# Two-block Flamingo model on one core: a new instruction order in the mLSTM stage, and matmuls without a reader beside it

## The chip, the cores and the metric

One core of one Trainium2 chip runs the whole program, all in fp32. The metric is the device time of one execution in microseconds (us). The engines are called by their names in the profile: PE is TensorE, DVE VectorE, ACT ScalarE, POOL GpSimd, SP SyncE (here only an issuer of DMAs).

## The reference

Two layers over x (4 batches x 256 tokens x 256 features) with a context of the same shape. Each has a mixer and an FFN, both behind a layer norm and added to x with a gain tanh(g):

```python
# layer 0, mixer: mLSTM, 16 heads of 16 features; q is the normalised x, k = v = context
log_f = log_sigmoid(fg); F = cumsum(log_f)            # gates ig, fg: [q, k, v] @ W + b
log_D = F[s] - F[t] + ig[t] for t <= s, else -inf
D = exp(log_D - max_t log_D)
C = (q @ k.T) / 4 * D
h = C / (max(|sum_t C|, exp(-max_t log_D)) + EPS) @ v
x += tanh(g) * (h - mean(h)) * rsqrt(var(h) + EPS) * ln_scale      # mean, var over a head's 16
# layer 0, FFN: 256 -> 1024 -> 256
x += tanh(g) * gelu(clip(round(h1 / 0.1), -32768, 32767) * 0.1) @ W2.T,  h1 = LN(x) @ W1.T
# layer 1, mixer: attention with RMS norms and rotary embedding (sin, cos of position * frequency)
# layer 1, FFN: 8 experts, each token goes to one
```

## The kernel before

Blocks follow each other with a barrier between them: inside a block each engine runs its own queue in the order written, and the next block starts when all queues of the last are done. First come loads and a layer norm (`layernorm_transposed`), then `mlstm_rows`, which turns the gates into rows for all batches: a chain of small instructions on VectorE and ScalarE. At its end SyncE moves rows (`flat_rows`) and then, at L262 to L267, issues eight transfers that spread rows of `ex` into `scr`.

The stage in question is `mlstm_and_ffn`. Its function `steps` runs `body(k, heads, ffn, rest)` for k = 0 to 5 on each engine, written out: `heads` (k < 4) is the mLSTM of batch k, `ffn` the second half of the mLSTM and the FFN's layer norm and up projection of batch k-1, `rest` the down projection of batch k-2, its sum into X and the next layer norm. A batch's heads are four units u = 0..3 (two blocks of 128 queries x two halves of 8 heads). A unit goes through

- TensorE `decay` (exponents into PSUM, L795), ScalarE `exponential` (into E), POOL `mask` (upper triangle to zero, L487);
- TensorE `scores` (L807), VectorE `product` (C = scores * E, L658), TensorE `values` (L835; for units 2 and 3 also L839, the state carried from block 0), ScalarE `copy_pv`, TensorE `back` (a transpose, L847), ScalarE `copy_num`.

PSUM holds one unit of scores and one of decays: scores(u+1) waits for product(u), decay(u+1) for the exp of u. E and C have two buffers. Then `normaliser`, ScalarE's `square`, `variance`, and 1/sqrt of the variance on POOL as two powers (`rsqrt_heads`, L482); `add_heads` adds the result to X, `ln_stats`, `rsqrt_ln`, `ln_normalise` (POOL, L471), `turn` and `copy_ln` make the transposed layer norm. The FFN: `up` in four quarters, `round_up` (ScalarE), `clip` (VectorE), `scale_up` (POOL), `gelu` (ScalarE), then `down` in 16 products, spread between the units of a later step.

Step 0 also computes the angles of the rotary embedding on VectorE (`angles`, L724 to L747) with scratch in the tile `a`, and their sine on ScalarE (L597). The order on ScalarE matters for tables too: exp, gelu and sin each need a table load when the last function was another.

Of the kernel before, what the change touches and what calls it, by code (L numbers as in the profile page):

```python
# [17 lines left out]
I32 = mybir.dt.int32  # L18
# [4 lines left out]
P = 128  # L23
B = 4
# [31 lines left out]
ROUND = 12582912.0  # L56
PI_CLAMP = 3.1415925
# [172 lines left out]
def mlstm_rows(nc, zps, gates_done, gate_b, sel, const, cols, ex, Gr, Mr, eR, scr, Qm, lnT, sums, ctx, ident, loads, ready):  # L230
    m_in, scr_in, q_ready = ready
    with ExitStack() as st:
# [24 lines left out]
        with nc.Block() as block:  # L257
            @block.sync
            def _(sp):
                sp.wait_ge(first_rows, 1)  # L260
                for blk in range(TPB):
                    flat_rows(sp, eR, Mr, 0, blk, m_in)  # L262
                sp.wait_ge(ex_done, 1)
                for b in range(B):
                    for hh in range(2):
                        src = ex[32 * b + HALF * hh:32 * b + HALF * hh + HALF, 3, :]
                        sp.dma_start(scr[:, b, hh, :], src.unsqueeze(1).to_broadcast([HALF, M_DH, P])  # L267
                                     ).then_inc(scr_in, 16)

            @block.tensor  # L270
            def _(pe):
                pe.wait_ge(ex_done, 1)
# [73 lines left out]

def flat_rows(sp, eR, Mr, b, blk, m_in):
# [12 lines left out]
def mlstm_and_ffn(nc, X, lnT, ctx, ctxT, num, Qm, V1, sums, cols, scr, Gr, Mr, eR, scale_row, const, ident, w1, w2, gains,  # L360
# [7 lines left out]
    TAIL = 9  # L368
    m_in, scr_in, q_ready = ready
    with ExitStack() as st:  # L370
# [13 lines left out]
        rs = m.sb("b_rs", [P, ROWS])  # L384
        fac = m.sb("b_fac", [P, ROWS])
# [12 lines left out]
        half_a = FC // 2  # L398
        ang = a[:, 0:half_a, :].rearrange("p f s -> p (f s)").rearrange("p (t r) -> p t r", r=ROT)
        turns = a[:, half_a:FC, :].rearrange("p f s -> p (f s)").rearrange("p (t r) -> p t r", r=ROT)  # L400
# [24 lines left out]
        var_done = m.sem("b_var_done")  # L425
        hve_done = m.sem("b_hve_done")
        rs_done = m.sem("b_rs_done")
# [20 lines left out]
        with nc.Block() as block:  # L448
            @block.sync
            def _(sp):  # L450
                load_attention(sp)
                for b in range(1, B):
                    for blk in range(TPB):
# [4 lines left out]
            def _(pool):  # L458
# [8 lines left out]
                def ln_normalise(b, n):  # L467
                    pool.wait_ge(rstd_done[n], b + 1)
                    wait_for(pool, turned[n], b)
                    for tt in range(TPB):  # L470
                        pool.tensor_scalar(ln[:, n, tt, :], X[:, b * TPB + tt, :], mv[:, n, tt, 0:1],  # L471
                                           rstd[:, n, tt:tt + 1], ALU.subtract, ALU.mult).then_inc(ln_done[n], 1)

                def variance_eps(b):
                    pool.wait_ge(var_done, b + 1)
                    pool.tensor_scalar(hve[:, :], vsum[:, :], 1.0 / M_DH, EPS, ALU.mult,
                                       ALU.add).then_inc(hve_done, 1)

                def rsqrt_heads(b, tt):
                    here = slice(tt * M_HEADS, (tt + 1) * M_HEADS)  # L480
                    pool.wait_ge(hve_done, b + 1)
                    pool.tensor_tensor(rs[:, here], hve[:, here], const[:, C_NEGHALF:C_NEGHALF + M_HEADS],  # L482
                                       ALU.pow).then_inc(rs_done, 1)

# [6 lines left out]
                def carried_queries(b):  # L491
                    pool.wait_ge(scr_in, 16 * B * HH)
# [13 lines left out]
                def body(k, heads, ffn, rest):  # L506
# [1585 lines left out]
```

## Time and profile before

| | us |
|---|---|
| three runs | 852.55, 858.47, 856.75 (median 856.75) |
| the profiled execution | 856.64, span 854.9 |
| mean granted clock of TensorE | 0.887 of full |
| TensorE / VectorE / ScalarE / POOL busy | 700.8 / 507.3 / 378.2 / 340.6 |
| gate rows, from 29 to the barrier | 29.0 to 49.5 |
| the stage, six steps | 49.5 to 244.4 |
| attention and experts | 244.4 to 854.9 |

A step's bounds are the ends of the last up projection of the step before (for step 0, of the last `back`) in the timeline of TensorE. The granted clock (PEclk) has two levels here, 1.00 (2.4 GHz) and 0.50 (1.2 GHz); a value between is a mean over a stretch. An fp32 matmul leaves two records, a transpose one.

### The profile page before, as it was taken

To read this page: it belongs to the slowest core of one execution; us is meant where nothing else is said; L and a number is where in the kernel's file an instruction comes from. 1 tells how busy PE (TensorE), PEld (TensorE's weight loads), DVE (VectorE), ACT (ScalarE), POOL (GpSimd) and SP (SyncE) were. 2 spreads that over 40 slices of the span, in tenths; PEclk is the share of its full clock that TensorE was granted. 3 is DMA by queue.
4 is the path that set the end of the run, shared out by engine and by line. 5 is a ranking of instruction groups with operands and counts; after the bars stand their busy time and mean duration, and the time that the engine had idled before them with its cause. 6 is when DMAs were issued, how large, how long until landed. Compare 5 with 4: busy or idle time off the path is not lost. (4 is left out here: it accounts for less than half of the span.)

```text
span 854.9 us, 11206 instructions
## 1 busy us (share of the span) xinstructions
PE 700.8 (82%) x3521; PEld 499.5 (58%) x3521; DVE 507.3 (59%) x1148; ACT 378.2 (44%) x773; POOL 340.6 (40%) x464
## 2 busy tenths in 40 slices
PE   0346888975757899999999989999989997269996
PEld 0222364644623577775788756877758886236663
DVE  2666424343058688875978848788688864213332
ACT  0312342522215566664666746666566662011110
POOL 4221637565266334551434704336334421302222
PEclk9755578988868799999999998999999998569998
DMA  8050000000056000000000000000000004922222
GB/s 263 29 173 2 2 2 2 1 1 0 1 177 241 2 1 1 1 1 13 1 1 1 1 16 0 0 1 0 1 0 1 2 1 142 310 67 43 45 47 28
DMA packets 26083, 34.58 MB, mean 40 GB/s; under 512 B 3279, under 2 KB 20175, under 8 KB 25679
## 3 DMA queue, kind: packets, MB, share of 16 engines
q1 hardware_dynamic: 21723, 29.58, 10.3%
q0 software_dynamic: 2544, 3.02, 2.4%
q10 hardware_dynamic: 1760, 1.32, 0.5%
q8 instruction: 25, 0.41, 0.2%
q14 instruction: 31, 0.25, 0.1%
HBM read 29.19 MB, written 6.17 MB: 41 GB/s over the span
## 5 line engine op out<-in xcount | busy, mean ns | idle before, releaser
L1117 POOL TENSOR_SCALAR c_probs<-c_probs,c_inv 128x512 f32<-128x512 f32 x128 | 88.8, 694 | 248.3 <-DVE c_inv L1271 247.7
L1163 ACT ACTIVATE c_probs<-c_sps,c_bias,c_scale 128x512 f32<-128x512 f32 x128 | 99.5, 777 | 110.9 <-DVE c_bias L1266 110.2
L1259 DVE TENSOR_REDUCE c_nmax<-c_sps 128x1 f32<-128x512 f32 x128 | 87.9, 687 | 59.8 <-PE c_sps L1433 56.4
L1457 PE MATMUL c_ops<-c_PTh,c_Vh 128*128 128x256 f32 x256 | 91.2, 356 | 4.6 <-DVE c_PTl L1276 2.6
L1276 DVE TENSOR_TENSOR c_PTl<-c_tps,c_PTh 128x512 fp32r<-128x512 f32 x128 | 87.6, 684 | 7.4 <-ACT c_PTh L1168 7.0
L1442 PE MATMUL c_tps<-const,c_probs 128*128 128x128 f32 x512 | 77.2, 273 | 0.0
L1168 ACT ACTIVATE c_PTh<-c_tps 128x512 fp32r<-128x512 f32 x128 | 75.5, 590 | 2.8 <-PE c_tps L1442 2.4
L1433 PE MATMUL c_sps<-c_KTh,c_qTh 128*128 128x512 f32 x128 | 71.2, 556 | 5.8 <-DVE c_KTl L1288 2.8
L1472 PE MATMUL c_wps<-wo,c_attnT 128*128 128x256 f32 x256 | 75.4, 380 | 0.0
L1457 PE MATMUL c_ops<-c_PTh,c_Vl 128*128 128x256 f32 x256 | 72.1, 281 | 0.0
L1457 PE MATMUL c_ops<-c_PTl,c_Vh 128*128 128x256 f32 x256 | 71.9, 281 | 0.0
L1377 PE MATMUL c_pps<-wq,c_kvT 128*128 128x512 f32 x124 | 64.7, 648 | 0.0
L1457 PEld LDWEIGHTS c_ops<-c_PTh,c_Vh 128*128 128x128 f32 x256 | 48.3, 188 | 27.8 <-issue 14.6
L1442 PEld LDWEIGHTS c_tps<-const,c_probs 128*128 128x128 f32 x512 | 59.9, 141 | 5.3 <-issue 3.2
L1457 PEld LDWEIGHTS c_ops<-c_PTl,c_Vh 128*128 128x128 f32 x256 | 48.3, 189 | 11.4 <-issue 8.8
L1800 POOL DMA_INDIRECT out<-g_ys,g_xs x15 | 23.4, 1558 | 78.5 <-DVE g_ys L1778 76.1
L1090 POOL TENSOR_TENSOR c_rn<-c_ve,const 128x4 f32<-128x4 f32 x48 | 50.4, 1049 | 4.0
L1433 PE MATMUL c_sps<-c_KTh,c_qTl 128*128 128x512 f32 x128 | 51.5, 402 | 0.0
L1433 PE MATMUL c_sps<-c_KTl,c_qTh 128*128 128x512 f32 x128 | 51.2, 400 | 0.0
L1457 PEld LDWEIGHTS c_ops<-c_PTh,c_Vl 128*128 128x128 f32 x256 | 48.2, 188 | 0.0
L807 PE MATMUL b_sps<-Qm,shared 64*128 64x512 f32 x64 | 29.7, 899 | 20.5 <-DVE b_C L658 20.5
L658 DVE TENSOR_TENSOR b_C<-b_sps,b_E 128x1024 f32<-128x1024 f32 x16 | 19.5, 1217 | 38.1 <-issue 26.3
(238 smaller groups left out, 1487.8 us busy)
## 6 DMA issues: line engine op xcount, KB each, us to landing
shared<-in_gate SPq DMA_DIRECT2D x8, 512.0 KB, 10.0
up<-in_up SPq DMA_DIRECT2D x8, 512.0 KB, 7.3
down<-in_down SPq DMA_DIRECT2D x8, 512.0 KB, 9.0
wq<-in_wqT SPq DMA_DIRECT2D x1, 2048.0 KB, 10.0
wo<-in_woT SPq DMA_DIRECT2D x1, 2048.0 KB, 8.8
sorted_x<-in_zero SPq DMA_DIRECT2D x1, 1927.5 KB, 15.2
g_xs<-sorted_x SPq DMA_DIRECT2D x15, 128.5 KB, 2.1
X<-in_x SPq DMA_DIRECT2D x1, 1024.0 KB, 7.7
```

The lines of the kernel that those rows point to most:

```text
L807: last = pe.matmul(sps[:, half, :].rearrange("p (n s) -> p n s", n=4), ctxT[rows, hh, t0:t0 + P], Qm[rows, hh, :, blk * P:(blk + 1) * P], ...
L1090: pool.tensor_tensor(rn[:, r, :], ve[:, r, :], const[:, C_NEGHALF:C_NEGHALF + REP], ALU.pow).then_inc(rn_done, 1)
L1117: pool.tensor_scalar(probs[:, i % 3, :], probs[:, i % 3, :], inv[:, i:i + 1], 1.0, ALU.mult, ALU.mult).then_inc(normed, 1)
L1163: act.activation(probs[:, i % 3, :], sps[:, i % 2, :], ACT.Exp, bias=bias[:, i:i + 1], scale=scale[:, i:i + 1], accum_out=total[:, i:i + 1 ...
L1168: act.activation(PTh[:, i // 2 % 2, :, i % 2, :], tps[:, i % 2, :].rearrange("p (k s) -> p k s", k=KT_TILES), ACT.Copy).then_inc(pt_high, 1)
L1259: dve.tensor_reduce(nmax[:, i:i + 1], sps[:, i % 2, :], AX.X, ALU.max, negate=True).then_inc(max_done, 1)
L1276: dve.tensor_tensor(PTl[:, i // 2 % 2, :, i % 2, :], tps[:, i % 2, :].rearrange("p (k s) -> p k s", k=KT_TILES), high, ALU.subtract).then_ ...
L1377: last = pe.matmul(proj_bank(r, early), kvT[:, c, tok * P:(tok + 1) * P], w, start=(c == 0), stop=(c == DC - 1))
L1433: last = pe.matmul(sps[:, i % 2, :], q[:, n, i % REP, :], k[:, kv, :], start=(j == 0), stop=(j == 2))
L1442: last = pe.transpose(tps[:, i % 2, k * P:(k + 1) * P], probs[:, i % 3, k * P:(k + 1) * P], ident)
L1457: last = pe.matmul(ops[:, 0, 0:2 * P], v[:, k, kv * HD:(kv + 1) * HD], pt[:, pair % 2, k, :, :].rearrange("p h s -> p (h s)"), start=(k == ...
L1472: last = pe.matmul(wps[:, 0, 0:D], attnT[:, h % 4, :], wo[:, h, :], start=(h == 0), stop=(h == HEADS - 1))
```

## The change

1. The eight `scr` transfers leave `mlstm_rows`. The next block issues two for each batch: those of batch 0 first, before the attention weights, those of batch b before its `flat_rows`. Each batch has its own semaphore.
2. TensorE gets matmuls that nobody reads: 12 calls (128x512, ident as the stationary operand) in `mlstm_rows` ahead of its transposes, and `keep_busy` 3+3+3+2 calls in each of the steps 0 and 1, where there is no down projection.
3. 1/sqrt of the head variance moves from POOL to VectorE (`inverse_root`: a seed from the bits of the number and three Newton steps, ten instructions of 128x32). `ln_normalise` moves from POOL to VectorE. `normaliser`, `square` and `variance` of batch k move from step k+1 to the end of step k.
4. The angles move from step 0 to step 4, in parts between the clips, with scratch in C; their sine moves behind everything else in step 5.
5. All queues of the stage get a new order: `scores` right behind `decay` in unit 0, `values(u)` ahead of `scores(u+1)`, four down products between the units, `copy_num` right behind `copy_pv`.

```diff
 # mlstm_rows, SyncE
-                sp.wait_ge(ex_done, 1)
-                for b in range(B):
-                    for hh in range(2):
-                        src = ex[32 * b + HALF * hh:32 * b + HALF * hh + HALF, 3, :]
-                        sp.dma_start(scr[:, b, hh, :], src.unsqueeze(1).to_broadcast([HALF, M_DH, P])
-                                     ).then_inc(scr_in, 16)
 # mlstm_rows, TensorE
+                for _ in range(12):
+                    pe.matmul(cps[:, 0, :], ident, lnT[:, 0, 0:512], start=True, stop=True)
                 pe.wait_ge(ex_done, 1)
 # mlstm_and_ffn, SyncE
+                spread_rows(sp, scr, ex, 0, scr_in)
                 load_attention(sp)
                 for b in range(1, B):
+                    spread_rows(sp, scr, ex, b, scr_in)
 # POOL
                     if heads:
                         mask(k, 0)
                         carried_queries(k)
-                    if ffn:
-                        variance_eps(k - 1)
-                        rsqrt_heads(k - 1, 0)
-                    if heads:
                         mask(k, 1)
                     if ffn:
-                        rsqrt_heads(k - 1, 1)
+                        rsqrt_ln(k - 1, 0)
                     if heads:
                         mask(k, 2)
-                    if ffn:
-                        rsqrt_ln(k - 1, 0)
-                        ln_normalise(k - 1, 0)
                     if rest:
                         rsqrt_ln(k - 2, 1)
-                        ln_normalise(k - 2, 1)
 # VectorE, new functions
+                def inverse_root(b):
+                    dve.wait_ge(step, TAIL * b + 8)
+                    dve.tensor_scalar(rs[:, :].bitcast(I32), hve[:, :].bitcast(I32), -0.5, ROOT_SEED, ALU.mult,
+                                      ALU.add).then_inc(step, 1)
+                    for i in range(3):
+                        dve.wait_ge(step, TAIL * b + 9 + 3 * i)
+                        dve.scalar_tensor_tensor(out=slope[:, :], in0=rs[:, :], scalar=-0.5, in1=rs[:, :],
+                                                 op0=ALU.mult, op1=ALU.mult).then_inc(step, 1)
+                        dve.wait_ge(step, TAIL * b + 10 + 3 * i)
+                        dve.tensor_tensor(slope[:, :], slope[:, :], hve[:, :], ALU.mult).then_inc(step, 1)
+                        dve.wait_ge(step, TAIL * b + 11 + 3 * i)
+                        dve.scalar_tensor_tensor(out=rs[:, :], in0=slope[:, :], scalar=1.5, in1=rs[:, :],
+                                                 op0=ALU.add, op1=ALU.mult).then_inc(step, 1)
...
+                def ln_normalise(b, n):
+                    dve.wait_ge(rstd_done[n], b + 1)
+                    wait_for(dve, turned[n], b)
+                    for tt in range(TPB):
+                        dve.tensor_scalar(ln[:, n, tt, :], X[:, b * TPB + tt, :], mv[:, n, tt, 0:1],
+                                          rstd[:, n, tt:tt + 1], ALU.subtract, ALU.mult).then_inc(ln_done[n], 1)
 # TensorE, new function
+                def keep_busy(n):
+                    for _ in range(n):
+                        pe.matmul(fps[:, 1, :], ident, w1[:, 0, 0:512], start=True, stop=True)
```

The new order of the three long queues, in one line for each (h: heads, f: ffn, r: rest, K = k == 4):

```text
VectorE: keys(k) h; inverse_root(k-1) f; product(k,0) h; add_heads(k-1), ln_stats(k-1,0) f; state(k), product(k,1) h;
  ln_normalise(k-1,0) f; product(k,2) h; add_ffn(k-2), ln_stats(k-2,1) r; product(k,3) h; base_angles, full_turns(0) K;
  ln_normalise(k-2,1) r; clip 0 f; reduce_angles(0) K; clip 1 f; clamp_angles(0) K; normaliser(k) h; clip 2 f;
  full_turns(1) K; variance(k) h; clip 3 f; reduce_angles(1), clamp_angles(1) K
ScalarE: exp 0, exp 1, copy_pv 0, copy_num 0, exp 2, copy_pv 1, copy_num 1, exp 3 h; copy_ln(k-1,0) f; copy_pv 2 h;
  round_up 0 f; copy_ln(k-2,1) r; copy_num 2, copy_pv 3 h; gelu 0, round_up 1 f; copy_num 3, square(k) h;
  gelu 1, round_up 2, gelu 2, round_up 3, gelu 3 f; in step 5: Sin
TensorE: decay 0, scores 0 h; down 0-3 r or keep_busy(3); state, decay 1, values 0, scores 1 h; down 4-7 or keep_busy(3);
  back 0, decay 2, values 1, scores 2 h; down 8-11 or keep_busy(3); back 1, decay 3 h; down 12-15 or keep_busy(2);
  values 2, scores 3 h; turn(k-1,0) f; back 2 h; up 0 f; turn(k-2,1) r; values 3 h; up 1 f; back 3 h; up 2, up 3 f
```

## Rows read from the trace of the kernel before

**Rows 1.** Busy time of each engine, PEclk, DMA share, GB/s, by stretch of the stage

```profile
42.30:49.50 7.20, 0.00 (x0) 0.01 (x1) 0.04 (x1) 0.00 (x0) 0.00 (x0) 0.50 0.36 65
49.50:85.70 36.20, 23.24 (x108) 10.48 (x108) 27.48 (x29) 9.48 (x13) 10.02 (x9) 0.50 0.24 90
85.70:120.60 34.90, 30.55 (x145) 16.82 (x144) 12.66 (x26) 13.16 (x22) 18.82 (x19) 0.61 0.01 2
120.60:159.00 38.40, 32.66 (x182) 21.14 (x181) 15.65 (x36) 15.10 (x25) 22.90 (x24) 0.87 0.01 2
159.00:196.50 37.50, 31.21 (x181) 20.15 (x180) 15.66 (x36) 15.10 (x25) 20.21 (x20) 0.91 0.00 1
196.50:244.40 47.90, 26.27 (x109) 21.46 (x108) 11.72 (x38) 8.63 (x15) 19.09 (x20) 0.80 0.00 0
```

**Rows 2.** Timeline (start us, us, engine, line): end of the gate rows

```profile
42.28 6.30 SPq L267 DMA_DIRECT2D scr<-ex  x8
...
49.52 0.76 PE L795 MATMUL b_eps<-eR,Gr 34*128 34x512 f32 x1 [10.90 <-PEq L257]
```

**Rows 3.** Timeline of step 0, where TensorE waits

```profile
61.08 3.25 DVE L740 SCALAR_TENSOR_TENSOR sc<-f_a,sc 128x1024 f32<-128x1024 f32 x2
...
66.98 2.08 PE L807 MATMUL b_sps<-Qm,shared 64*128 64x512 f32 x4 [6.39 <-DVE b_C L658]
```

**Rows 4.** Busy time by stretch, columns as in rows 1: four stretches with one clock

```profile
86.00:95.80 9.80, 9.80 (x36) 4.24 (x36) 3.57 (x10) 4.89 (x7) 5.63 (x5) 0.50 0.01 2
110.70:112.60 1.90, 1.90 (x6) 1.54 (x6) 0.00 (x0) 0.38 (x1) 0.24 (x1) 0.50 0.00 0
126.50:139.00 12.50, 12.50 (x81) 7.43 (x79) 5.41 (x8) 2.61 (x4) 9.11 (x7) 1.00 0.01 2
...
29.00:34.00 5.00, 0.00 (x0) 0.00 (x0) 4.38 (x5) 3.82 (x5) 4.74 (x5) 1.00 0.00 0
```

**Rows 5.** Timeline of TensorE at full clock

```profile
134.79 0.73 PE L795 MATMUL b_eps<-eR,Gr 34*128 34x512 f32 x2
...
135.82 1.13 PE L807 MATMUL b_sps<-Qm,shared 64*128 64x512 f32 x4
...
153.77 0.43 PE L835 MATMUL b_pvT<-b_C,V 128*32 128x128 f32 x8
...
155.22 1.89 PE L866 MATMUL f_fps<-f_lnTb,shared 128*128 128x256 f32 x8
...
258.82 1.88 PE L1377 MATMUL c_pps<-wk,c_kvT 128*128 128x512 f32 x4
260.54 1.88 PE L1399 MATMUL c_rps<-wv,c_kvT 128*128 128x512 f32 x4
```

**Rows 6.** Grouped instructions of the first 280 us (busy us, mean ns | idle before)

```profile
L482 POOL TENSOR_TENSOR b_rs<-b_hve,const 128x16 f32<-128x16 f32 x8 | 23.3, 2911 | 0.3
...
L471 POOL TENSOR_SCALAR f_ln<-X,f_mv,f_rstd 128x256 f32<-128x256 f32 x16 | 19.4, 1219 | 0.9
...
L176 DVE TENSOR_SCALAR l_ln<-X,l_mv,l_rstd 128x256 f32<-128x256 f32 x8 | 2.8, 406 | 7.8 <-PE l_lnps L209 7.8
...
L597 ACT ACTIVATE sc<-sc 128x2048 f32<-128x2048 f32 x1 | 1.9, 1911 | 1.3 <-DVE sc L747 1.3
...
L597 ACT ACT_TABLE_LOAD x1 | 1.3, 1283 | 0.0
```

**Rows 7.** Busy time by stretch, columns as in rows 1: small VectorE instructions in a row

```profile
206.60:210.10 3.50, 0.00 (x0) 0.00 (x0) 3.29 (x10) 0.00 (x0) 0.00 (x1) 0.73 0.00 0
122.70:123.74 1.04, 0.41 (x1) 0.41 (x2) 0.92 (x4) 1.02 (x2) 0.00 (x0) 0.59 0.00 0
```

**Rows 8.** The tile b_rs: its reader, ns min/median/max

```profile
L686 DVE TENSOR_TENSOR b_fac<-b_rs,b_rden x4: 191/1058/1062, 99.1 to 206.6; 128x32 f32<-128x32 f32 x4
```

**Rows 9.** Timeline: first product of step 3, last down projection

```profile
165.22 1.23 DVE L658 TENSOR_TENSOR b_C<-b_sps,b_E 128x1024 f32<-128x1024 f32 x1 [3.13 <-POOL b_E L487]
...
229.68 7.17 PE L876 MATMUL f_fps<-w,f_a 128*128 128x256 f32 x32 [2.51 <-ACT f_a L579]
```

More of the change, by code:

```diff
@@ L56 @@
 ROUND = 12582912.0
+ROOT_SEED = 1597463007.0
 PI_CLAMP = 3.1415925
@@ L227, in _, with mlstm_rows @@
                                    ACT.Copy).then_inc(stored, 1)
-def mlstm_rows(nc, zps, gates_done, gate_b, sel, const, cols, ex, Gr, Mr, eR, scr, Qm, lnT, sums, ctx, ident, loads, ready):
-    m_in, scr_in, q_ready = ready
+def mlstm_rows(nc, zps, gates_done, gate_b, sel, const, cols, ex, Gr, Mr, eR, Qm, lnT, sums, ctx, ident, loads,
+               ready):
+    m_in, q_ready = ready
     with ExitStack() as st:
@@ L344, in _, with spread_rows @@
                         last.then_inc(first_rows, 1)
+def spread_rows(sp, scr, ex, b, scr_in):
+    for hh in range(M_HEADS // HALF):
+        src = ex[32 * b + HALF * hh:32 * b + HALF * hh + HALF, 3, :]
+        sp.dma_start(scr[:, b, hh, :], src.unsqueeze(1).to_broadcast([HALF, M_DH, P])).then_inc(scr_in[b], 16)
 def flat_rows(sp, eR, Mr, b, blk, m_in):
@@ L752, in body @@
                     if ffn:
-                        normaliser(k - 1)
+                        inverse_root(k - 1)
                     if heads:
@@ L756, in body @@
                     if ffn:
-                        variance(k - 1)
+                        add_heads(k - 1)
+                        ln_stats(k - 1, 0)
                     if heads:
                         state(k)
-                    if not ffn and not rest:
-                        angles(0)
-                    if heads:
                         product(k, 1)
-                    if not ffn and not rest:
-                        angles(1)
                     if ffn:
-                        add_heads(k - 1)
-                        ln_stats(k - 1, 0)
+                        ln_normalise(k - 1, 0)
                     if heads:
@@ L775, in body @@
                         product(k, 3)
-                    if ffn:
-                        for n in range(4):
-                            clip(k - 1, n)
+                    if k == B:
+                        base_angles()
+                        full_turns(0)
+                    if rest:
+                        ln_normalise(k - 2, 1)
+                    if ffn:
+                        clip(k - 1, 0)
+                        if k == B:
+                            reduce_angles(0)
+                        clip(k - 1, 1)
+                        if k == B:
+                            clamp_angles(0)
+                    if heads:
+                        normaliser(k)
+                    if ffn:
+                        clip(k - 1, 2)
+                        if k == B:
+                            full_turns(1)
+                    if heads:
+                        variance(k)
+                    if ffn:
+                        clip(k - 1, 3)
+                    if k == B:
+                        reduce_angles(1)
+                        clamp_angles(1)
                 steps(body)
@@ L883, in body @@
                         decay(k, 0)
+                        scores(k, 0)
                     if rest:
                         down(k - 2, 0, 4)
-                    if heads:
-                        scores(k, 0)
-                    if rest:
-                        down(k - 2, 4, 7)
+                    elif heads:
+                        keep_busy(3)
                     if heads:
@@ L927, in body @@
                     if heads:
-                        values(k, 3)
+                        back(k, 3)
                     if ffn:
                         up(k - 1, 2)
-                    if heads:
-                        back(k, 3)
-                    if ffn:
                         up(k - 1, 3)
@@ L1872, in flamingo @@
             m_in = [m.sem(f"m_in{k}") for k in range(TPB)]
-            scr_in = m.sem("scr_in")
+            scr_in = [m.sem(f"scr_in{b}") for b in range(B)]
             q_ready = m.sem("q_ready")
```

136 lines of the change are left out of this document (64 added, 72 removed).

## The prediction

> **What bounds the kernel now.** I read the busy time and granted clock by stretch first, then the timeline engine by engine, then the grouped instructions. The change touches only what lies before 244.4 us; the 610 us behind it keep their code, and I take them as they are. The stage has six steps: step k runs the heads of batch k, the FFN of batch k-1 and the down projection of batch k-2. Steps 0 to 3 take 36.2, 34.9, 38.4 and 37.5 us, and the last two together 47.9 [rows 1]. No engine is full in any of them, so each is set by a chain through four engines. In steps 0 and 1 the granted clock is also low, 0.50 and 0.61.
>
> Ahead of the stage, from 42.3 to 49.5, all compute engines stand still [rows 1]: SyncE issues eight transfers for 6.30 us, and TensorE starts at 49.52 [rows 2]. In step 0 VectorE works at angles (L740) while TensorE waits 6.39 us for a product [rows 3].
>
> **The clock.** From 86.0 to 95.8 TensorE is busy all the time and the clock stays at 0.50 (1.2 GHz): mostly decay, scores and values, products over 34 or 64 rows or 32 columns. From 110.7, in the up projection (128 rows and columns), it stays at 0.50 for 1.9 us more and rises behind that. From 126.5 to 139 it is 1.00 (2.4 GHz) with the same narrow products, but with down matmuls between them. From 29 to 34 it is 1.00 with no matmul at all [rows 4]; from 42.3 it is 0.50 [rows 1]. The Trainium skill, "TensorE: Matmul & The Clock Gate", Part 1, says that activity releases the throttle and speaks of how busy the engine has been. By that alone 9.8 us of full busy time would have raised it; the row shows that they did not, so it decides.
>
> **The prices** at full clock: values 0.7 (eight of its sixteen records are 0.43), values with the carried state 1.45 (153.77 to 155.22), decay 0.73, scores 1.13, an up quarter 1.9. Four records of 128x512 come 1.72 behind four others (258.82 to 260.54) [rows 5]; an fp32 call of 512 columns is two records, so one padding call is 0.86, and 1.7 at half clock. Three are 2.6 or 5.1.
>
> **Part by part.**
>
> *Eight scr transfers leave the gate-row block.* The next block started 0.94 behind the last issue (48.58 to 49.52) [rows 2]; it now starts at 42.3 + 0.94, say 43.3: gain 6.2. The new block issues two of them first, 0.79 each. POOL waits for them in carried_queries(0), with mask(0,1) queued behind, whose product is due 8 us into the step: nothing, and 2 or 3 us if they land 5 us late. On SyncE they stand ahead of the attention weights; the others stand ahead of flat_rows, a step before their use.
>
> *Twelve padding calls in the gate rows*, 10.3 us from 29.0 at full clock: the transposes behind them were at 37.7 and end near 40, before 42.3: free. At half clock they would end near 50 and delay the next block by 7; the clock was 1.00 there [rows 4], so I take nothing. Whether the level lasts over the 3 idle us to 43.3 is open.
>
> *Step 0.* Its angles go to step 4. TensorE now sets it: decays 2.9, scores 4.5, values 4.3, state and backs 2.1, eleven padding calls 9.5: 23.3. At the end values(3) and back(3) wait 1.4 for product(3) and for a copy: 24.7 at full clock. If it begins at half clock, the first batch of padding raises it some 6.5 us in, which costs 3.3: 28.0. The middle is 26.4: gain 9.8.
>
> *Step 1*, T from its start, full clock. VectorE ends batch 0 first: normaliser, variance and the next keys, to T+3.2. inverse_root has ten small instructions at 0.25, as four in a row show (1.04) [rows 7]: to T+5.6. product(0) ends T+6.8; add_heads and ln_stats, ten instructions, take 3.5 [rows 7], state 0.5; product(1) ends T+12.0. TensorE ends its first padding at T+4.4 and decay(1) at T+5.8, waits 1.1 for product(0), pads, is at values(1) at T+12.3 and waits no more: scores(3) ends T+22.0; turn, back(2) and the copy of lnT T+23.3; four up quarters, values(3) and back(3) T+32.4. Gain 2.5. Without padding the same walk ends near T+29: here it fills waits and also costs.
>
> *Steps 2 and 3.* POOL loses two powers of 2.91 and four normalisations of 1.22; VectorE does the latter in 0.41 [rows 6]. On ScalarE gelu(2) now stands ahead of round_up(3), and on VectorE the normaliser and variance stand between the clips, ahead of POOL's scale_up: the last gelu ends 3.9 behind the last up quarter, before 2.7. The next exp waits for it: product(0) ends T+8.7, before T+7.5 (165.22 + 1.23 less 159.0) [rows 9]. Then product(1) ends T+14.0, product(2) T+17.4, the down parts T+20.6, add_ffn and ln_stats T+22.7; mask(3) stands behind rsqrt_ln on POOL to T+24.9; product(3) T+26.2, turn(k-2,1) T+27.7; values(3), three up quarters and back(3) T+35.1. Gain 3.3 and 2.4.
>
> *Steps 4 and 5* (T = 196.5). inverse_root, add_heads, ln_stats and the normalisation end T+10.4; the down matmuls T+11.1. Then VectorE is the bound: the angles, eighteen instructions of 0.7 or 1.2, stand between the clips and ahead of the second normalisation, and the last gelu ends T+28.8 (before 229.6, T+33). Down takes 7.2 [rows 9], add_ffn to the last copy 6.0. Sin was hidden in step 0; now nothing runs beside it: table load 1.28 and activation 1.91 [rows 6] lie on the path. End T+45.2, before T+47.9: gain 2.7. If Sin were hidden it would be 5.9. That the angles now lie in the buffer of C costs nothing: its last reader, values of batch 3, ends in step 3.
>
> The Trainium skill, "ScalarE: Activation LUTs", What ACT_TABLE_LOAD costs, speaks against that last move: a switch of tables costs a load and a drain, 2.66 us together. The row shows the load alone at 1.28. By the page step 5 would end 1.4 later, and the sum would be 835.
>
> *Losses.* inverse_root meets POOL's scale_up and masks. The row of b_fac shows the price of meeting POOL: 1.06 in the median, 0.19 at the shortest [rows 8]. At 0.5 to 0.9 on each of three chains: 1.9. The waits of 2 us at T+1.9 and T+7.1 of steps 2 and 3 can drop the clock, as some did before (0.87 and 0.91 on average) [rows 1]. One such fall costs about 2, and I take one.
>
> Sum: 6.2 + 9.8 + 2.5 + 3.3 + 2.4 + 2.7 - 1.9 - 2.0 = 23.0. The profiled execution took 856.6 (span 854.9), the median is 856.75: 856.6 - 23.0 = 833.6, **834**. Own range: step 0 at its ends (1.7 either way), none to three falls of the clock (+2, -4), 3 for the walks: 824 to 842.
>
> **Rivals.**
> *A: VectorE becomes the chain.* It takes over powers and normalisations. If inverse_root costs 0.5 an instruction (5 us), steps 1 to 3 give back their 8.2 and steps 4 and 5 some 1: 843. For it: rows 8. Against: POOL has 10.7 us a step less to do, so they meet less often.
> *B: the padding only costs (slower).* If the product with ident does not raise the clock, steps 0 and 1 pay 18.8 for padding instead of 9.5, and their narrow work doubles: step 0 23.2 + 18.8 + 3 = 45, step 1 about 51, 37 more than forecast: 871. It turns slower than before once 0.6 of both steps run at 0.50. For it: a fully busy TensorE at 0.50 in rows 4. Against: full-width work raised the clock in the same rows.
> *C: the spread transfers land late*, or the clock comes up late in step 0 only. 6 to 8 us of the gain of step 0 are lost: 841.
> *D: better.* The clock is up at 43.3 and never falls, POOL does not disturb, the tail is shorter: 833.6 - 1.7 - 2.0 - 1.9 - 5 = 823.
>
> **How the numbers follow.** Chances: forecast 0.62, A 0.15, B 0.05, C 0.06, D 0.12. The range reaches to A and D: 822 to 846; outside are B and the far ends of A, C and D. Within 1% begins at 848.2 (about what a measurement of this kernel can tell from no change): the far end of A, 0.05. Slower: B, 0.05. Faster: 0.90.
>
> **What would show it.** Right: TensorE's first product of the stage at 43 to 44; a granted clock of 1.00 for most of steps 0 and 1; steps of about 26, 32, 35 and 35 us, the last two 45; Sin alone for 3.2 us at the end; 610 us behind it. Wrong: the start, if the transposes end behind 42; step 0, if the clock is 0.50 behind the first padding; steps 1 to 3, if inverse_root takes more than 3 us or products wait for it; steps 2 and 3, if TensorE waits for gelu more than 2.1 us at their head.

## The result, and the profile after

The changed kernel takes **830.48 us** (four runs, 829.67 to 831.30) against 856.95 for the kernel before (four runs, 852.55 to 858.47): ratio 0.970, 95% interval 0.9668 to 0.9732. The profiled executions have spans of 829.1 and 854.9. I had forecast 834, with 822 to 846 as the range. The total lies 3.5 us below the forecast. The steps behind it don't all agree: two large misses cancel, a longer end of the stage and a shorter attention.

| stretch | before | forecast | after |
|---|---|---|---|
| first product of the stage at | 49.5 | 43.3 | 43.59 |
| step 0 | 36.2 | 26.4 | 26.23 |
| step 1 | 34.9 | 32.4 | 34.24 |
| step 2 | 38.4 | 35.1 | 35.62 |
| step 3 | 37.5 | 35.1 | 34.97 |
| steps 4 and 5, to the end of the stage | 47.9 | 45.2 | 51.65 |
| from the first projection of the attention to the end | 607.3 | as before | 599.9 |

Busy time by stretch of the changed kernel, columns as in [rows 1], one row for each of the lines above from the gate rows on:

```profile
36.30:43.59 7.29, 4.12 (x13) 1.76 (x11) 6.34 (x21) 1.12 (x2) 0.00 (x0) 1.00 0.03 6
43.59:69.82 26.23, 24.80 (x130) 11.11 (x130) 9.38 (x10) 6.29 (x11) 8.82 (x9) 0.93 0.40 137
69.82:104.06 34.24, 33.28 (x168) 17.84 (x167) 17.04 (x45) 12.51 (x22) 10.29 (x13) 0.91 0.03 6
104.06:139.68 35.62, 30.13 (x182) 19.73 (x181) 19.38 (x52) 15.32 (x25) 12.20 (x17) 0.95 0.01 2
139.68:174.65 34.97, 30.32 (x181) 20.03 (x180) 19.29 (x52) 15.20 (x25) 9.69 (x13) 0.95 0.00 1
174.65:226.30 51.65, 30.28 (x108) 23.81 (x108) 31.24 (x69) 11.41 (x16) 10.69 (x12) 0.80 0.00 0
```

The clock was 0.50 and 0.61 in steps 0 and 1 [rows 1] and is now 0.93 and 0.91. POOL's busy time in step 2 fell from 22.9 to 12.2.

The end of the gate rows, timelines of TensorE and of SyncE, to be set beside [rows 2]. The padding begins at 29.55, the transposes behind it run at 39.93, and the block ends behind SyncE's last `eR` transfer:

```profile
29.55 10.54 PE L269 MATMUL a_cps<-shared,const 128*128 128x512 f32 x24 [0.32 <-PEq L155]
39.93 0.49 PE L272 MATMUL a_cps<-const,ex 128*128 128x128 f32 x3
...
40.21 2.54 SPq L354 DMA_DIRECT2D eR<-Mr  x4
43.38 1.45 SPq L348 DMA_DIRECT2D scr<-ex  x2
```

The start of step 1, timeline of TensorE. The first batch of three padding calls ran almost wholly at half clock (4.57, where three calls take 2.6 or 5.1), the second almost wholly at full clock:

```profile
72.68 4.57 PE L874 MATMUL f_fps<-shared,const 128*128 128x512 f32 x6
...
79.93 2.84 PE L874 MATMUL f_fps<-shared,const 128*128 128x512 f32 x6
```

VectorE at the head of step 2 (timeline). The first instruction of the inverse root takes 0.59, the nine others 0.19 each. Behind them VectorE waits for the mask, so the root is covered:

```profile
106.91 0.59 DVE L661 TENSOR_SCALAR b_rs<-b_hve 128x32 int32<-128x32 int32 x1
107.54 0.19 DVE L665 SCALAR_TENSOR_TENSOR b_slope<-b_rs 128x32 f32<-128x32 f32 x1
...
109.35 0.19 DVE L670 SCALAR_TENSOR_TENSOR b_rs<-b_slope,b_rs 128x32 f32<-128x32 f32 x1
111.72 1.22 DVE L631 TENSOR_TENSOR b_C<-b_sps,b_E 128x1024 f32<-128x1024 f32 x1 [2.18 <-POOL b_E L472]
```

Steps 4 and 5, timelines of TensorE and ScalarE. The down projections take 8.84 and 9.88, where [rows 9] has 7.17; Sin stands alone at the end, and the attention starts behind it:

```profile
178.58 8.84 PE L902 MATMUL f_fps<-w,f_a 128*128 128x256 f32 x32 [3.94 <-ACT f_a L556]
...
195.08 7.13 PE L892 MATMUL f_fps<-f_lnTb,shared 128*128 128x256 f32 x24 [0.69 <-ACT lnT L543]
207.21 9.88 PE L902 MATMUL f_fps<-w,f_a 128*128 128x256 f32 x32 [4.99 <-ACT f_a L556]
...
222.83 1.28 ACT L594 ACT_TABLE_LOAD   x1
224.12 1.91 ACT L594 ACTIVATE sc<-sc 128x2048 f32<-128x2048 f32 x1
...
229.19 1.19 PE L1406 MATMUL c_pps<-wk,c_kvT 128*128 128x512 f32 x1 [7.01 <-DMA c_kvT<-in_ctxT]
```

The same part of the kernel before had the low clock in a stretch in which TensorE was busy for only 5.53 of 13.7 us:

```profile
208.20:221.90 13.70, 5.53 (x17) 4.45 (x18) 3.78 (x16) 1.19 (x2) 6.66 (x8) 0.50 0.00 1
```

The attention has the same instructions in both kernels, yet it differs. If each instruction of ScalarE is compared with the same one in the other kernel, the changed kernel is 3.0 us ahead at 45 us behind the first projection, 1.0 more at 166, 3.3 more at 272, and nothing more to the end. Busy time by stretch around these three places, first of before (247.64 is its first projection), then of after (229.19):

```profile
247.64:292.34 44.70, 36.41 (x99) 19.25 (x100) 31.97 (x59) 21.97 (x40) 25.67 (x37) 0.79 0.52 189
393.79:413.79 20.00, 17.87 (x80) 11.62 (x80) 16.16 (x40) 13.33 (x31) 7.79 (x13) 0.91 0.05 15
499.74:519.74 20.00, 15.81 (x49) 9.22 (x49) 10.31 (x23) 8.32 (x18) 3.49 (x6) 0.83 0.05 15
```

```profile
229.19:273.90 44.71, 35.94 (x113) 19.21 (x114) 35.09 (x66) 23.50 (x43) 26.83 (x38) 0.88 0.51 189
375.34:395.34 20.00, 17.81 (x91) 12.74 (x91) 17.64 (x43) 13.41 (x30) 9.50 (x16) 1.00 0.02 7
481.29:501.29 20.00, 17.62 (x76) 11.60 (x76) 15.47 (x38) 11.25 (x24) 6.58 (x12) 0.91 0.04 14
```

### The profile page after: what moved, and what is told of

Read it like the earlier page. It is cut to its first block and busy times, and to the rows that moved or that the text cites. A ratio compares the mean times of both kernels' runs of the same rounds, so it can differ in the third digit from the quotient of the medians.

```text
span 829.1 us, 11375 instructions
## 1 busy us (share of the span) xinstructions
PE 709.6 (86%) x3589; PEld 504.1 (61%) x3589; DVE 521.3 (63%) x1208; ACT 377.3 (46%) x772; POOL 301.2 (36%) x436
## 5 line engine op out<-in xcount | busy, mean ns | idle before, releaser
L1406 PE MATMUL c_pps<-wq,c_kvT 128*128 128x512 f32 x124 | 60.3, 610 | 0.0
L1462 PE MATMUL c_sps<-c_KTl,c_qTh 128*128 128x512 f32 x128 | 51.1, 399 | 0.0
L902 PE MATMUL f_fps<-w,f_a 128*128 128x256 f32 x128 | 36.7, 446 | 14.0 <-ACT f_a L556 14.0
L902 PEld LDWEIGHTS f_fps<-w,f_a 128*128 128x128 f32 x128 | 27.9, 225 | 25.4 <-ACT f_a L556 16.4
```

The source lines that it names most:

```text
L902: last = pe.matmul(fps[:, 0, tt * D:(tt + 1) * D], a[:, fc, tt * P:(tt + 1) * P], w2[:, fc, :], start=(fc == 0), stop=(fc == FC - 1))
L1406: last = pe.matmul(proj_bank(r, early), kvT[:, c, tok * P:(tok + 1) * P], w, start=(c == 0), stop=(c == DC - 1))
L1462: last = pe.matmul(sps[:, i % 2, :], q[:, n, i % REP, :], k[:, kv, :], start=(j == 0), stop=(j == 2))
```

## The experiments

All times are medians beside runs of the kernel before on the same chip: 856.18 for e1 to e4, 856.33 for e5 to e8, 854.49 for e9 to e11, 855.75 for e12. The lengths of steps and stretches are those of one profiled execution. They scatter too: the first product of the stage comes at 43.59 in the changed kernel, at 43.26 in e5 and at 45.08 in e6, which have the same code up to there.

**e1, e2, e3: is the padding worth its time?** e1 leaves out the 22 calls of steps 0 and 1, e2 the 12 calls in the gate rows, e3 all of them.

```diff
 # e1 and e3
                 def keep_busy(n):
-                    for _ in range(n):
-                        pe.matmul(fps[:, 1, :], ident, w1[:, 0, 0:512], start=True, stop=True)
+                    pass
 # e2 and e3
-                for _ in range(12):
-                    pe.matmul(cps[:, 0, :], ident, lnT[:, 0, 0:512], start=True, stop=True)
```

> The changed kernel without the 22 padding calls of steps 0 and 1 (the 12 in the gate rows stay). Theory 1, the padding buys the full clock: steps 0 and 1 fall back to a granted clock near 0.5 until the up projection of step 1; all their narrow products double, step 0 takes 26 to 28 us (with padding 26.2) and step 1 33 to 36 (with padding 34.2), so the padding is worth 0 to 3 us and the time is 830 to 834. Rival, the padding only costs: the clock stays at 1.00 without it, each step loses 5 us, 820. Behind the stage, from the first projection of the attention to the end: changed kernel 599.9 us, kernel before 607.3. If that depends on how the clock's falls in the attention happen to lie, it can be anything from 600 to 608 here.

> The changed kernel without the 12 padding calls in the gate rows. Theory 1: the clock has fallen to 0.50 when step 0 begins (changed kernel: 1.00 from 42.3 to 43.5), the first decay, scores and padding batch run at half speed, step 0 takes 29 us in place of 26.2, the time is 833. Rival: the first padding batch of step 0 also ran partly at half speed with them, so they bring nothing: 830.5. From the first projection of the attention to the end 600 to 608, as in the run without the padding of the steps.

> The changed kernel without any padding. Theory 1: steps 0 and 1 at a granted clock of 0.50 until the up projection, step 0 27 to 29, step 1 33 to 36: 831 to 836. Rival, the padding only costs: 820 to 822. If both kinds of padding act on their own, the two single removals add up to this one.

| | us | ratio to before, 95% | step 0 | step 1 |
|---|---|---|---|---|
| changed kernel | 830.48 | 0.970 (0.9668 to 0.9732) | 26.23 | 34.24 |
| e1 | 827.82 | 0.9668 (0.9652 to 0.9684) | 22.25 | 34.34 |
| e2 | 829.95 | 0.9696 (0.968 to 0.9713) | 26.49 | 34.92 |
| e3 | 826.16 | 0.9645 (0.9629 to 0.9661) | 25.90 | 31.92 |

e1 and e3 came out between their two theories. e2 cannot be told from the changed kernel, and the intervals of e1 and the changed kernel overlap a little; that of e3 lies below. The two single removals (2.7 and 0.5) and the joint one (4.3) differ by no more than the executions scatter.

Steps 0 and 1 by stretch, columns as in [rows 1], first e1, then e3:

```profile
43.66:65.91 22.25, 18.22 (x108) 8.37 (x108) 9.38 (x10) 6.50 (x11) 8.82 (x9) 0.69 0.49 161
65.91:100.25 34.34, 29.33 (x145) 15.86 (x144) 17.87 (x45) 12.72 (x22) 10.18 (x13) 0.65 0.03 5
```

```profile
43.83:69.73 25.90, 23.45 (x109) 10.29 (x109) 9.38 (x10) 6.50 (x11) 8.33 (x9) 0.50 0.43 139
69.73:101.65 31.92, 26.66 (x146) 14.88 (x145) 17.88 (x45) 12.72 (x22) 10.19 (x13) 0.73 0.03 6
```

The padding does raise the clock: step 0 is at 0.93 with it and at 0.50 to 0.69 in the three traces without it. And it does not pay. With every product at half speed step 0 takes 25.9 us, with padding at nearly full speed 26.2; without any padding the kernel is 4.3 us faster. In e1 the clock comes up in step 0 without padding, and the step takes only 22.25. In e11, which has the same instructions as e3 in the gate rows and in steps 0 and 1, it comes up too, and the step takes 22.18. The 25.90 of e3 is thus one execution of several: it was the slowest of e3's four (827.96; the others 825.73 to 826.31). The gain of step 0 over before (36.2) is not the padding's (e8 shows whose it is).

**e4: the eight transfers back in the gate rows.**

```diff
 # mlstm_rows, SyncE: all eight scr transfers again, behind flat_rows; the next block issues none
+                sp.wait_ge(ex_done, 1)
+                for b in range(B):
+                    for hh in range(2):
+                        src = ex[32 * b + HALF * hh:32 * b + HALF * hh + HALF, 3, :]
+                        sp.dma_start(scr[:, b, hh, :], ...)
-                spread_rows(sp, scr, ex, 0, scr_in)
```

> The changed kernel with the eight scr transfers back at the end of the gate-row block. Theory 2: SyncE's 6.3 us of issuing return to the path, TensorE starts the stage at 49.8 in place of 43.6, and with 10 us of idle behind the padding of the gate rows the clock is 0.50 again there, 2 to 3 us more: 836.7 to 839.5. Rival: the transfers were hidden anyway, 830.5. From the first projection of the attention to the end 600 to 608: if this stretch changes by more than 1 us although nothing in it or just before it differs, its length depends on when it starts and not on what it does.

Measured: 837.95, ratio 0.979 (0.9773 to 0.9808), 7.5 above the changed kernel. SyncE and the first product in its timelines:

```profile
42.43 6.43 SPq L351 DMA_DIRECT2D scr<-ex  x8
...
49.80 0.76 PE L818 MATMUL b_eps<-eR,Gr 34*128 34x512 f32 x1 [9.76 <-PEq L259]
```

The stage starts 6.2 later, as the term said, and the spans differ by 6.1 (step 0 0.6 longer, step 1 0.9 shorter). The profiled executions themselves took 837.23 and 831.13, which is 6.1 apart as well; the 1.4 by which the medians differ more is scatter between executions.

**e5: Sin in step 4, beside other work.** ScalarE's queue has it behind gelu(3) of step 4.

```diff
-                    if k == B + 1:
+                    if k == B:
                         act.wait_ge(arg_ready, 2)
                         act.activation(sc[:, :, :, :], sc[:, :, :, :], ACT.Sin)
```

> The changed kernel with Sin at the end of step 4 on ScalarE, behind the last gelu, where it waits for the last angle (209.6 + 0.7 in the changed kernel) beside the down projection, in place of the end of step 5. Theory 3: Sin and its table load lay alone on the path, the stage ends 3.2 us earlier. Theory 4 for the stretch behind it (from the first attention projection to the end: 599.5 to 599.9 us in the changed kernel and in the four variants so far, 607.3 before): it depends on how long TensorE stood idle before its first projection, 7.0 us in all five, 3.9 before. Here the idle is 3.9 again, so the stretch should be 607 again and the time 830.5 - 3.2 + 7.4 = 834.7. Rival: the stretch is short for another reason that the change brought, it stays at 600 and the time is 827.3.

Measured: 826.42, ratio 0.9655 (0.9631 to 0.968); steps 4 and 5 up to the first projection take 51.27 in place of 54.54, which is the 3.2 of load and activation. ScalarE's timeline has both where TensorE works at the down projection:

```profile
206.81 1.28 ACT L594 ACT_TABLE_LOAD   x1
209.95 1.91 ACT L594 ACTIVATE sc<-sc 128x2048 f32<-128x2048 f32 x1 [1.85 <-DVE sc L752]
```

**e6: e5, and padding only where TensorE waits in steps 4 and 5.**

```diff
+                def keep_busy_late(n):
+                    for _ in range(n):
+                        pe.matmul(sps[:, 0, :], ident, w1[:, 0, 0:512], start=True, stop=True)
 # ahead of both turns of the last batch: 1 and 3 calls; ahead of the wait for gelu of the last two downs: 4
```

> As the run with Sin early, and with padding calls at four idle places of steps 4 and 5: four ahead of each of the two down projections, one and three ahead of the turns of batch 3. Theory 5, the falls of the clock are what made steps 4 and 5 longer than forecast (down 8.84 and 9.88 in place of 7.17, the last turn 1.11 in place of 0.66): with padding the down projections take 7.2 to 7.5 and the stage is 3 to 5 us shorter than with Sin early alone. Rival: the padding delays what stands behind it and gives nothing, as in steps 0 and 1: 0 to 2 us longer. The stretch behind: 607 if it goes by the idle time of 3.9 us, 600 if not; with the clock perhaps still up at the first projection it could also be 2 us shorter than either.

Measured: 824.29, ratio 0.9621 (0.959 to 0.9653); steps 4 and 5 up to the first projection take 47.55, 3.7 less than in e5. TensorE's timeline:

```profile
180.04 7.17 PE L911 MATMUL f_fps<-w,f_a 128*128 128x256 f32 x32 [0.51 <-ACT f_a L557]
...
194.87 5.45 PE L899 MATMUL f_fps<-f_lnTb,shared 128*128 128x256 f32 x24 [0.69 <-ACT lnT L544]
...
205.89 8.86 PE L911 MATMUL f_fps<-w,f_a 128*128 128x256 f32 x32 [2.15 <-ACT f_a L557]
```

The first down is back at 7.17 and the ups at 5.45 (7.13 in the changed kernel); the second down still takes 8.86. This is what shows that the falls of the clock lengthened them. Here padding fills a wait that is there anyway, and it pays 3.7 in these steps. The whole kernel shows less of it: the median is 2.1 below that of e5 with overlapping intervals, and the spans differ by 1.1, because the profiled execution of e6 began its stage 1.8 later and took 0.7 more behind it. e11, with this padding and Sin early, is 7.2 below e3, which fits 3.2 and 3.7.

**e7: the kernel before with Sin as last instruction of its stage.** It asks whether the idle time ahead of the attention sets what happens in it.

```diff
 # before, ScalarE: Sin leaves step 0
+                    if k == B + 1:
+                        act.wait_ge(arg_ready, 2)
+                        act.activation(sc[:, :, :, :], sc[:, :, :, :], ACT.Sin)
```

> The kernel before with one edit: Sin at the end of step 5, angles still in step 0. Theory 4 (idle time ahead of the attention sets the falls of the clock in it): TensorE is idle for 7.1 us in place of 3.9, the stretch from the first projection to the end is 600 in place of 607.3, the stage 3.2 longer less the table loads that step 0 and 1 save (0 to 2): 856.2 + 3.2 - 7.4 - 1 = 851. Rival: the stretch is 607 in this kernel whatever comes before: 858 to 859.

Measured: 858.36, ratio 1.0019 (1.0003 to 1.0035). The idle time of TensorE ahead of the attention grew from 3.9 to 7.35, and steps 4 and 5 up to it from 51.1 to 54.7, but the stretch behind is 607.7: about as in before. In e5 and e8 the idle time is 3.8 and 3.9, and the stretch 599.5 and 599.4. That theory is refuted.

**e8: the angles and Sin back in step 0, the rest as changed.** The scratch of the angles is again in `a`, and Sin stands behind exponential(0, 3); the cut shows VectorE's part of step 0.

```diff
                         state(k)
+                        if k == 0:
+                            base_angles(); full_turns(0); reduce_angles(0); clamp_angles(0)
                         product(k, 1)
+                        if k == 0:
+                            full_turns(1); reduce_angles(1); clamp_angles(1)
```

> The changed kernel with the angles and Sin back in step 0, between its products as before. Theory 6: in step 0 VectorE is the chain again, its products wait for the angles, step 0 takes 33 to 36 us in place of 26.2 while steps 4 and 5 lose the angles and Sin: 4 to 6 us less for the angles, 3.2 for Sin; the stage 0 to 2 us longer or shorter in sum, the move of the angles by itself is worth nearly nothing. Rival: the angles fit into VectorE's idle time in step 0 (with padding it idles 14 of 26 us) and cost 2 us there: the stage is 6 us shorter. The idle time ahead of the attention is 3.9 here, so by theory 4 the stretch behind is 607, else 600.

Measured: 831.91, ratio 0.9715 (0.9685 to 0.9745), 1.4 above the changed kernel. Step 0 by stretch:

```profile
43.68:78.38 34.70, 27.21 (x131) 12.01 (x131) 26.28 (x28) 9.48 (x13) 8.52 (x9) 0.82 0.31 103
```

VectorE is busy for 26.28 of it (9.38 without the angles), and the step takes 34.70, 8.5 more. Steps 4 and 5 up to the first projection take 46.4 in place of 54.5, 8.1 less. So moving angles and Sin gains 8.5 in step 0 and costs 8.1 at the end, 3.2 of it for Sin alone: nearly a wash. It also shows where step 0's gain of 10.0 came from: 8.5 of it goes when the angles come back.

**e9: the kernel before once more**, with no edit but an empty line, to see whether the attention's 607.3 is a matter of the execution.

> The kernel before, unchanged but for one empty line in its text: a second look at it. Open is why the attention and the experts, whose code is the same, take 607.3 us in the trace of before and 599.9 in the trace of the changed kernel. The first thing that differs there is the moment at which TensorE's granted clock rises behind the first projection (5.1 us behind its start against 3.9), and then the clock falls at +34, +150 and +264 us in before and only at +24 and +258 in the changed kernel. Theory (the moments at which the clock can change lie differently against the work in each execution): with another execution of the same kernel the clock rises at another distance from the first projection, the list of falls is another one, and the stretch takes something between 599 and 608, not 607.3 again. Rival (a property of the kernel: what ran before leaves something behind that sets the clock in the attention): the rise comes again at 5.0 to 5.1, the falls at +34, +150 and +264, and the stretch takes 607 to 608.

Measured: one run, 856.02. The first projection is at 246.95, and the stretch behind it takes 607.3 again, with the clock falling at the same places, 36, 152 and 264 us in. The first two stretches as above:

```profile
246.95:291.65 44.70, 36.40 (x99) 19.25 (x100) 31.84 (x59) 22.01 (x40) 25.54 (x37) 0.79 0.51 187
393.10:413.10 20.00, 17.89 (x81) 11.70 (x80) 16.24 (x40) 13.36 (x31) 7.86 (x14) 0.91 0.05 15
```

The theory did not hold in this second trace: the pattern came again, and e7 has it too. Two traces of one kernel make chance unlikely and don't exclude it; the executions of the kernel before reach from 852.55 to 858.47, and only two of them were traced.

In the stage itself the two executions do differ. From 86.0 to 94.8 TensorE is busy all the time at 0.50 in both. Then the clock comes up in e9 and stays down in before, under the same instructions; first e9, then before:

```profile
95.00:98.00 3.00, 0.95 (x5) 0.51 (x6) 1.23 (x1) 1.21 (x2) 3.00 (x3) 1.00 0.00 0
```

```profile
95.00:98.00 3.00, 1.35 (x5) 0.77 (x6) 1.22 (x1) 1.21 (x2) 3.00 (x3) 0.50 0.00 0
```

**e10: the inverse root back on POOL** as two powers, ahead of mask(1); the ten instructions leave VectorE.

```diff
 # POOL
                         carried_queries(k)
+                    if ffn:
+                        rsqrt_heads(k - 1, 0)
+                        rsqrt_heads(k - 1, 1)
+                    if heads:
                         mask(k, 1)
```

> The changed kernel with one part undone: the inverse root of the head variance is again two powers on POOL, behind carried_queries and ahead of mask(1); its ten instructions on VectorE are gone. Theory (VectorE has room, POOL had not): the two powers at 2.91 us each stand ahead of mask(1), whose product VectorE and scores wait for, and add_heads waits for them; against the 2.3 us of the ten instructions steps 1, 2 and 3 get 1 to 3 us longer each, the whole 833 to 838. Rival (VectorE has become the chain, the ten instructions and their meeting with POOL lie on it): without them steps 1 to 3 get shorter by up to 2.3 us each, the whole 824 to 829.

Measured: 853.88, ratio 0.9987 (0.9971 to 1.0003). Both theories missed by far: nearly the whole gain is gone. Steps 1 to 3 take 38.45, 43.61 and 43.48. Timelines of POOL and VectorE at the head of step 2, which starts at 110.57:

```profile
118.80 5.78 POOL L474 TENSOR_TENSOR b_rs<-b_hve,const 128x16 f32<-128x16 f32 x2
124.54 1.09 POOL L479 TENSOR_SCALAR_AFFINE_SELECT b_E<-b_E 128x1024 f32<-128x1024 f32 x1
...
118.24 1.22 DVE L642 TENSOR_TENSOR b_C<-b_sps,b_E 128x1024 f32<-128x1024 f32 x1 [4.73 <-issue]
124.61 1.06 DVE L675 TENSOR_TENSOR b_fac<-b_rs,b_rden 128x32 f32<-128x32 f32 x1 [5.15 <-POOL b_rs L474]
...
129.35 1.21 DVE L642 TENSOR_TENSOR b_C<-b_sps,b_E 128x1024 f32<-128x1024 f32 x1
```

In the new order `add_heads` stands second in VectorE's queue, ahead of product(1). It waits 5.15 us for the powers, and product(1) starts 11.1 behind product(0) (5.5 in the changed kernel, at 111.72 and 117.24). The new order of VectorE needs the root on VectorE: parts 3 and 5 of the change can't be priced apart by adding. The spans differ by 25.9: 20.7 lie in steps 1 to 3, 2.8 in the stretch behind the first projection (602.7), and 2.3 ahead of step 1. No run has the new order or the move of `ln_normalise` by itself, so how the 6.0 us won in steps 1 to 3 divide between them is not shown.

**e11: what paid, without what didn't**: Sin early and late padding as in e6, no padding in the gate rows and in steps 0 and 1.

> The changed kernel with the sine in step 4 beside the angles' last use of VectorE (as in the run e5), the late padding in front of the turns and downs of the last two steps (as in e6), and without the 12 calls in the gate rows and the 22 calls in steps 0 and 1 (as in e3). Theory (padding costs where TensorE is on the chain and pays only where it waits anyway): both savings add up, 824.3 - 4.3 = 820, range 818 to 822. Rival (the early padding is needed for the clock of later steps once the rest is tight): 823 to 826, no better than e6.

Measured: **818.96**, ratio 0.9575 (0.9552 to 0.9597), the fastest of all, 11.5 below the changed kernel. Steps 0 and 1, then 4 and 5 up to the first projection:

```profile
42.61:64.79 22.18, 19.32 (x109) 8.71 (x109) 9.38 (x10) 6.51 (x11) 8.30 (x9) 0.67 0.49 162
64.79:98.77 33.98, 27.88 (x146) 15.34 (x145) 17.63 (x45) 12.62 (x22) 10.26 (x13) 0.70 0.03 6
...
169.23:216.69 47.46, 35.95 (x133) 24.74 (x132) 34.45 (x72) 11.42 (x16) 13.01 (x14) 0.94 0.04 13
```

The savings of e3 and e6 add up (824.3 - 4.3 = 820, measured 819.0). Its mean granted clock is 0.930, lower than the changed kernel's 0.941, and it is faster.

**e12: the kernel before with seven padding calls** in the waits at the end of its stage, so that the clock is up when the attention starts.

```diff
 # before, TensorE, turn of the last batch in step 5
+                    if b == B - 1 and n == 1:
+                        keep_busy_late(6)      # ahead of the wait; one more call behind the transposes
                     pe.wait_ge(ln_done[n], TPB * b + TPB)
```

> The kernel before with seven padding calls in its step 5: six while TensorE waits 5.78 us for the last normalisation (rows of the end of the stage), one behind the last transposes. Nothing else changes, so the stage itself should keep its length within 0.5 us. Open is the stretch from the first projection of the attention, which takes 607.3 in two traces of before and 599 to 603 in the traces of the changed kernel and its variants. Theory (the state in which the stage hands over sets it: how long after the first projection the clock rises, 5.0 to 5.1 us in the kernels with 607, 3.4 to 4.2 in the others, and through it the falls at +34, +150 and +264): with the clock up at or shortly behind the first projection the fall at +34 is gone, the stretch takes 598 to 603 and the whole 848 to 853. Rival (it is something else in the kernel before, and the late rise only goes with it): the falls at +34, +150 and +264 are there again; only the 2 us of the first projections are won, stretch 605 to 607, whole 854 to 856.

Measured: 852.35, ratio 0.9957 (0.994 to 0.9974); the stretch behind the first projection takes 604.2. First and second of the three places:

```profile
247.13:291.83 44.70, 34.47 (x113) 18.54 (x113) 35.35 (x65) 23.52 (x43) 26.68 (x38) 0.92 0.51 187
393.28:413.28 20.00, 18.29 (x89) 12.78 (x89) 16.98 (x42) 12.56 (x28) 9.19 (x16) 0.91 0.02 6
```

It lies between the theories. At the first place it runs level with the changed kernel (3.0 us ahead of before at +45), at the two others it has the falls of before and wins nothing.

e12 changed the level of the clock at the first projection. It left alone another thing in which the traces differ: how far behind the first projection the first fall of the clock comes. That is 25.4 to 25.7 us in before, e7, e9 and e12, all of which fall again near 150 and at 261 to 264; 23.7 to 24.6 in the changed kernel and in e1 to e6, e8 and e10, which have no fall near 150 and one at 259 to 260; and 24.9 in e11, which has a fall at 148 and none near 260. So the offset of the clock's changes against the work is a rival that goes with the falls in all fourteen traces, and no run moved it by itself.

## Why the prediction was right, point by point

**Start of the stage: right.** 43.59 for 43.3; the padding in the gate rows ended at 40.1, ahead of the barrier. With the transfers back (e4) the stage starts 6.2 later again.

**Step 0: right in size, wrong on the worth of the padding.** 26.23 for 26.4, with TensorE busy for 24.80 of it and the clock at 0.93, as walked. I had reckoned with padding as the price of a high clock. e1, e11 and e3 show that the same step without padding takes 22.25, 22.18 or 25.9, with a clock of 0.69, 0.67 and 0.50. So 9.5 us of padding bought less than they cost. Rival B (the padding only costs) was right about the padding's sign and wrong in its size and its reason: the clock did rise, and the padding costs 4.3 us in all, not 37. My reading behind it, that the narrow products of [rows 4] do not bring the clock up, held only for that execution: in e9 it came up under them.

**Step 1: forecast 1.9 too short.** I walked it at full clock. The first three calls, at 4.57 where I had 2.6 for them, and the scores ahead of them ran at half clock. e1, e3 and e11 have the step at 34.3, 31.9 and 34.0 without padding, at clocks of 0.65, 0.73 and 0.70, so here too the padding wins nothing. The 29 us that I had walked without padding were for a full clock, which none of them had.

**Steps 2 and 3: right.** 35.62 and 34.97 for 35.1. product(0) of step 2 ended at T+8.9 for T+8.7.

**Losses: 3.9 taken, 2.2 found, and elsewhere.** Steps 1 to 3 came out 1.8 and 0.5 longer and 0.1 shorter than walked, nearly all by the clock at the head of step 1. Of the meeting with POOL, for which I had taken 1.9, nothing reaches the chain in step 2: the ten instructions take 2.6 together (2.5 reckoned), and VectorE waits 2.18 behind them. Rival A (VectorE becomes the chain) is refuted there. e10 shows the other side: VectorE's order holds only with the root on its own queue.

**Steps 4 and 5: the term that failed.** I forecast a gain of 2.7 (to 45.2), they lost 3.75 (51.65). The last gelu ended at T+32.5, not T+28.8; down took 9.88, not 7.2; add_ffn to the last copy 5.7 for 6.0; load and Sin 3.2 as said. My price for a down was [rows 9], where the clock was up. In before the clock was down from 208 to 222, mostly where TensorE had nothing to do; in the new order it falls under the downs and the ups, which took 8.84, 9.88 and 7.13, where full clock gives 7.17, 7.17 and 5.45: 6.1 more together, of a miss of 6.45. The one fall of the clock that I had taken, 2.0, was too little. The padding of e6 gives the first down and the ups their 7.17 and 5.45 back, and the last gelu then ends at T+29.8. Angles and Sin: mechanism and price were right (e5, e8), and moving both was nearly a wash.

The Trainium skill, "ScalarE: Activation LUTs", What ACT_TABLE_LOAD costs, has a drain of 1.38 us beside the load of 1.28. The trace does not agree: the load starts at 222.83, 0.01 behind the last copy, and the activation at 224.12, so the switch cost 1.28 and the page's 1.4 more did not come.

**The 610 us behind: taken as they are, and they were not.** They got 7.4 us shorter (607.3 to 599.9), which hid the miss of steps 4 and 5. That is luck: with 607.3 again the changed kernel would have been at about 838, 4 above the forecast. The time lies at three places where the clock falls in before: 3.0, 1.0 and 3.3. In e12, where TensorE was handed over at full clock, the first 3.0 were won. The other 4.3 **stay open**. Excluded are the idle time ahead (e5, e7, e8) and, for the 4.3, the level of the clock at the first projection (e12); chance is unlikely by e9; the offset of the clock's changes against the work was not tried. In the ten traces of the changed kernel and its variants the stretch takes 599.4 to 602.7, in the three of before, e9 and e7 607.3 to 607.7.

The sum, then, against the spans: 5.9 + 10.0 + 0.7 + 2.8 + 2.5 - 3.4 (up to the first projection) + 7.4, which is 25.8 before rounding, where I had 23.0. A right total was no proof of its terms. My own range was also added wrongly: its terms give 827 for the low end, not 824; the stated range went by rival D and does not hang on it.

## What to carry to other kernels

A high granted clock is no gain by itself: e11 is faster than the changed kernel at a lower mean clock, and step 0 took 26.2 us at 0.93 with padding and 25.9 at 0.50 without. In this kernel padding paid where TensorE waits for another engine anyway and products of 128 rows and columns stand behind the wait (steps 4 and 5, 3.7 us), and cost where TensorE is itself the chain (steps 0 and 1).

A price from a row holds only at that row's clock. When a reorder changes where TensorE waits, reckon each matmul behind a new wait at both levels; here that was the largest miss within the stage.

Before a part of a change is priced alone, look at what its result stands ahead of in the reader's queue. Two powers of 2.9 us on POOL in each step cost 21 us over three steps (e10), because VectorE's queue had been ordered around a root that it computes itself.

## What I had not expected of the hardware

The clock can come up without padding, under the stage's own products. In e1 four scores take 2.08 at half clock and 1.13 at full clock five us later (TensorE's timeline):

```profile
55.97 2.08 PE L829 MATMUL b_sps<-Qm,shared 64*128 64x512 f32 x4
...
60.95 1.13 PE L829 MATMUL b_sps<-Qm,shared 64*128 64x512 f32 x4
```

In e3, with the same products in the same order, it stayed down through all of step 0, and in [rows 4] through 9.8 us in which TensorE never paused. The instructions alone do not decide it: e11 has those of e3 up to the end of step 1, and its clock came up in step 0; e9 has those of [rows 4], and its clock came up at 94.8. What decides was not tried, and so one trace of a stretch is not enough to say that its products leave the clock down. The Trainium skill, "TensorE: Matmul & The Clock Gate", Part 1, has activity release the throttle: e1, e9 and e11 fit that, e3 and [rows 4] don't.

The same code behind a barrier took 7.4 us of 600 more in one kernel than in the other, and again so in the second trace of that kernel.
